# Two 16-head cross attentions regrouped by half heads with the softmax division after the value product, and norm inverse roots on GpSimd

**Profiler page.** How to read it: one execution, slowest core, us unless ns; L and a number is a source line. 1 busy time by engine, 2 the same in 40 slices (tenths; PEclk the granted TensorE clock), 3 DMA queues, 4 the chain that set the end, 5 groups by cost and what they waited for, 6 DMA issues and landing times. The chain is left out here.

```text
span 621.3 us, 8870 instructions
## 1 busy us (share of the span) xinstructions
PE 482.0 (78%) x3148; PEld 326.0 (52%) x3150; DVE 422.4 (68%) x1240; ACT 278.1 (45%) x627; POOL 114.6 (18%) x65
## 2 busy tenths in 40 slices
PE   5555858899718978998998987767848899785866
PEld 3334644344405557687786786424435347564635
DVE  4658951999682368869779786549964576569553
ACT  2347624465313745483673542247732332254331
POOL 1005523555280000000000000168600000101000
PEclk9767985999856789999999998879975899976769
DMA  8500000000000000000000000000010000000001
GB/s 333 225 0 2 1 1 0 1 2 1 2 1 1 1 1 0 1 2 1 1 2 1 1 1 2 0 1 2 1 36 1 0 1 1 1 1 1 1 1 34
DMA packets 5055, 10.27 MB, mean 17 GB/s; under 512 B 530, under 2 KB 3730, under 8 KB 4628
## 3 DMA queue, kind: packets, MB, share of 16 engines
q1 hardware_dynamic: 5012, 9.71, 4.2%
HBM read 9.19 MB, written 0.52 MB: 16 GB/s over the span
## 5 line engine op out<-in xcount | busy, mean ns | idle before, releaser
L938 PE MATMUL bank<-HT,pack 128*128 128x256 f32 x128 | 41.1, 417 | 9.4 <-DVE scratch L972 4.9
L215 PE MATMUL bank<-pack,H 128*128 128x128 f32 x56 | 16.7, 436 | 36.7 <-DVE H L202 36.5
L1299 POOL TENSOR_TENSOR KT<-scratch 128x512 f32<-128x512 f32 x2 | 2.5, 1265 | 216.7 <-DVE scratch L1290 216.7
L1030 DVE TENSOR_REDUCE rowmax<-bank 128x8 f32<-128x512 f32 x32 | 22.0, 686 | 26.6 <-PE bank L1151 26.4
L1177 PE MATMUL bank<-scratch,probsT 128*128 128x128 f32 x256 | 35.2, 282 | 1.8 <-ACT probsT L1227 1.1
L1177 PEld LDWEIGHTS bank<-scratch,probsT 128*128 128x128 f32 x256 | 32.7, 194 | 6.9 <-issue 3.7
L753 ACT ACTIVATE probs<-probs 128x512 f32<-128x512 f32 x32 | 19.6, 630 | 35.1 <-DVE probs L802 35.1
L797 DVE TENSOR_REDUCE rowmax<-bank 128x8 f32<-128x512 f32 x32 | 20.8, 683 | 20.7 <-PE bank L649 20.7
L1151 PE MATMUL bank<-KBD,scratch 128*128 128x128 f32 x256 | 33.8, 275 | 0.0
L215 PEld LDWEIGHTS bank<-pack,H 128*128 128x128 f32 x56 | 9.6, 178 | 45.1 <-issue 31.0
L1233 ACT COPY QT<-bank 128x256 f32<-128x256 f32 x32 | 11.9, 373 | 46.0 <-PE bank L1159 46.0
(11 more groups left out here) (322 smaller groups left out, 1232.4 us busy)
## 6 DMA issues: line engine op xcount, KB each, us to landing
pack<-in_pack SPq DMA_DIRECT2D x1, 2048.0 KB, 10.8
pack<-in_pack SPq DMA_DIRECT2D x1, 1736.0 KB, 15.3
pack<-in_pack SPq DMA_DIRECT2D x1, 1163.5 KB, 18.2
pack<-in_pack SPq DMA_DIRECT2D x1, 576.5 KB, 5.3
X<-in_x SPq DMA_DIRECT2D x1, 512.0 KB, 4.4
ctxT<-in_ctxt SPq DMA_DIRECT2D x1, 512.0 KB
pack<-in_pack SPq DMA_DIRECT2D x1, 512.0 KB, 11.6
QT<-in_ctx SPq DMA_DIRECT2D x1, 512.0 KB
```

Source lines behind the costliest of these rows:

```text
L215: ins = pe.transpose(bank[banks[t // 4]][:, P * (t % 4):P * (t % 4) + P], src(t), ident)
L938: ins = pe.matmul(out[:, 0:2 * P], W("e_k" if kind == "K" else "e_q", P * i, P), HT[:, 2 * P * q:2 * P * q + 2 * P], start=True, stop=True)
L1030: o.link(v.tensor_reduce(m, scores, AX.X, ALU.max))
```

**Starting point.**

| what | value |
|---|---|
| median of three runs | 621.99 us |
| profiled execution: its own time, and its span | 623.08 us, 621.3 us |
| TensorE matmul, weight load | 482.0 us (78%), 326.0 us (52%) |
| VectorE | 422.4 us (68%) |
| ScalarE | 278.1 us (45%) |
| GpSimd | 114.6 us (18%) |
| mean granted TensorE clock | 0.879 of full speed |

**Task.**

```python
def _layernorm(x, axis=-1, eps=1e-05):
    m = jnp.mean(x, axis=axis, keepdims=True)
    v = jnp.var(x, axis=axis, keepdims=True)
    return (x - m) / jnp.sqrt(v + eps)

def _L1_xattn_ref(...):                 # 16 heads of 8, 64 queries and 64 keys in each of 16 batches
    scores = einsum('bhqd,bhkd->bhqk', Q, K) * scale + bias     # bias: slope of the head times distance
    e = jnp.exp(scores - jnp.max(scores, axis=-1, keepdims=True))
    attn = e / (1.0 + jnp.sum(e, axis=-1, keepdims=True))
    out = einsum('bhqk,bhkd->bhqd', attn, V)
    return out.transpose(0, 2, 1, 3).reshape(b, q_len, DIM) @ W_o.T

def _L2_xattn_ref(...):                 # same sizes; q and k get a rotary embedding
    attn = jax.nn.softmax(einsum('bhqd,bhkd->bhqk', q, k) * SCALE, axis=-1)
    return (attn @ v).transpose(0, 2, 1, 3).reshape(B, T_q, DIM) @ Wo.T

x = x + tanh(g_xattn[0]) * _L0_xattn_ref(_layernorm(x), ctx, ...)
x = x + tanh(g_ffn[0])   * _L0_ffn_ref(_layernorm(x), ...)
x = x + tanh(g_xattn[1]) * _L1_xattn_ref(_layernorm(x), ctx, ctx, ...)
x = x + tanh(g_ffn[1])   * _L1_ffn_ref(_layernorm(x), ...)     # its router has a layernorm too
x = x + tanh(g_xattn[2]) * _L2_xattn_ref(_layernorm(x), ctx, ...)
x = x + tanh(g_ffn[2])   * _L2_ffn_ref(_layernorm(x), ...)
x = x + tanh(g_xattn[3]) * _L3_xattn_ref(ctx, _layernorm(x), ...)
x = x + tanh(g_ffn[3])   * _L3_ffn_ref(_layernorm(x), ...)
```

**Change tried.** In both attentions the spread keys keep only 8 head slots: rows 0 to 63 carry heads 0 to 7 and rows 64 to 127 heads 8 to 15, and a score product contracts over 64 rows. GpSimd writes all of them, for all 8 tiles, and ScalarE none. In cross1 the bias of the second half is added by VectorE, that of the first half still by an identity product. The scores come ahead of the transposes in TensorE's slot, and the transposes take the exponentials undivided. The sums come from eight more products with columns of ones (and a one-row product for the 1 in the denominator of cross1); VectorE then takes a 128x128 reciprocal and multiplies the output by it. Each pipeline is one slot shorter. All eleven norms take the inverse root on GpSimd, by an addition and a power of -0.5, and VectorE's reciprocal goes.

```diff
+RING_Q, RING_V = 8, 5
-RING_K, RING_Q, RING_V = 4, 8, 5
-POOL_HEADS = 12
...
-                order.link(v.reciprocal(rstd[:, 4 * j:4 * j + 4], rstd[:, 4 * j:4 * j + 4]))
...
-        def norm_scalar(a, n):
+        def norm_pool(g, n):
             for j in range(2):
-                a.wait_ge(var_ready, 2 * n + j + 1)
-                a.activation(rstd[:, 4 * j:4 * j + 4], MV[:, 4 * j:4 * j + 4, 1], ACT.Sqrt, bias=W("eps"))\
-                    .then_inc(std_ready, 1)
+                half = slice(4 * j, 4 * j + 4)
+                g.wait_ge(var_ready, 2 * n + j + 1)
+                g.tensor_scalar(shifted[:, half], MV[:, half, 1], EPS, None, ALU.add).then_inc(own_pool, 1)
+                g.wait_ge(own_pool, 2 * n + j + 2)
+                g.tensor_tensor(rstd[:, half], shifted[:, half], minus_half[:, 0:4], ALU.pow).then_inc(std_ready, 1)
+            g.wait_ge(std_ready, 2 * n + 2)
...
-        lead_s, lead_n, lead_t, lead_pv, lead_out = 2, 3, 4, 5, 6
+        lead_s, lead_t, lead_pv, lead_out = 2, 3, 4, 5
...
         def attend_tensor(pe, A):     # scores, now first in the slot
-                    for half in range(2):
-                        if g > 0:
-                            pe.wait_ge(a_sub, 2 * (g - 1) + half + 1)
-                        if A.biased:
-                            pe.matmul(bank[S_BANK[half]][:, :], ident,
-                                      bias1[:, i, 8 * half:8 * half + 8, :].rearrange("p h k -> p (h k)"),
-                                      start=True, stop=False)
-                        for b in range(2):
-                            ins = pe.matmul(bank[S_BANK[half]][SEQ * b:SEQ * b + SEQ, :],
-                                            QT[:, q0 + SEQ * b:q0 + SEQ * b + SEQ],
-                                            A.keys[:, g % RING_K, b, 8 * half:8 * half + 8, :]
-                                            .rearrange("p h k -> p (h k)"), start=not A.biased, stop=True)
-                        ins.then_inc(a_s, 1)
+                    pe.wait_ge(a_kbd, g + 1)
+                    if g > 0:
+                        pe.wait_ge(a_sub, 2 * g - 1)
+                    if A.biased:
+                        pe.matmul(bank[S_BANK[0]][:, :], ident,
+                                  bias1[:, i, 0:8, :].rearrange("p h k -> p (h k)"), start=True, stop=False)
+                    if g > 0:
+                        pe.wait_ge(a_sub, 2 * g)
+                    for b in range(2):
+                        for half in range(2):
+                            rows = slice(SEQ * half, SEQ * half + SEQ)
+                            ins = pe.matmul(bank[S_BANK[half]][SEQ * b:SEQ * b + SEQ, :],
+                                            QT[rows, q0 + SEQ * b:q0 + SEQ * b + SEQ],
+                                            A.keys[rows, i, b].rearrange("p h k -> p (h k)"),
+                                            start=not A.biased or half == 1, stop=True)
+                            if b == 1:
+                                ins.then_inc(a_s, 1)
...
+                    if A.biased:      # behind the value products
+                        pe.matmul(bank[O_BANK][:, P:2 * P], W("ones", rows=1), W("ones", rows=1),
+                                  start=True, stop=False)
+                    for j in (0, 2, 4, 6, 1, 3, 5, 7):
+                        at = 1024 * (g % 2) + P * j
+                        ins = pe.matmul(bank[O_BANK][V_COLS * (j // 2):V_COLS * (j // 2 + 1), P:2 * P],
+                                        W("sum_cols", V_COLS * (j % 2), V_COLS), PTB[:, at:at + P],
+                                        start=(j % 2 == 0 and not A.biased), stop=(j % 2 == 1))
...
         def attend_scalar(a, A):
-                    for h in range(POOL_HEADS, HEADS):
-                        ins = a.mul(A.keys[:, g % RING_K, :, h, :], keys, W("head_rows", h, 1))
-                    ins.then_inc(a_kbd[1], 1)
...
-                    a.copy(OTB[:, P * (g % 2):P * (g % 2) + P], bank[O_BANK][:, 0:P]).then_inc(a_ots, 1)
...
         def attend_vector(v, o, A):
-                    for half in range(2):
-                        v.wait_ge(a_exp, 2 * g + half + 1)
-                        v.tensor_reduce(sums[half], probs[:, 8 * half:8 * half + 8], AX.X, ALU.add)\
-                            .then_inc(a_sum, 1)
...
-                            o.link(v.tensor_scalar(sums[half], sums[half], 1.0, None, ALU.add))
-                        v.reciprocal(sums[half], sums[half]).then_inc(a_inv, 1)
...
-                    v.tensor_scalar(r, sums[0], gated, None, ALU.mult).then_inc(a_r, 1)
...
-                    v.scalar_tensor_tensor(probs[:, 8:16], probs[:, 8:16], gated,
-                                           sums[1][:, :, None].to_broadcast([P, 8, SEQ]), ALU.mult, ALU.mult)\
-                        .then_inc(a_norm[1], 1)
...
+                        if A.biased and half == 1:
+                            o.link(v.tensor_tensor(scores, scores, bias1[:, i, 8:16, :], ALU.add))
                         v.tensor_reduce(m, scores, AX.X, ALU.max).then_inc(a_max, 1)
...
+                    v.reciprocal(inverse, bank[O_BANK][:, P:2 * P]).then_inc(a_inv, 1)
...
+                    v.tensor_tensor(OTB[:, P * (g % 2):P * (g % 2) + P], bank[O_BANK][:, 0:P], inverse, ALU.mult)\
+                        .then_inc(a_ots, 1)
...
         def attend_pool(gp, A):
-                    shape = [P, 2, POOL_HEADS, SEQ]
+                shape = [P, 2, PAIRS_H, SEQ]
...
-                    gp.tensor_tensor(probs, probs, r[:, :, None].to_broadcast([P, 8, SEQ]), ALU.mult)\
-                        .then_inc(a_norm[0], 1)
```

More of the change, by code:

```diff
@@ L54 @@
     ("pk_group", 32), ("pk_mean", P), ("pk_down", P), ("pk_up", P),
-    ("a1_q", P), ("a1_k", P), ("a1_v", P), ("a1_o", P), ("head_rows", HEADS),
+    ("a1_q", P), ("a1_k", P), ("a1_v", P), ("a1_o", P), ("sum_cols", 2 * V_COLS), ("head_rows", PAIRS_H),
     ("r_w1", AE_HID), ("r_g", 1), ("r_b", 1), ("r_w2", AE), ("prio", AE),
@@ L99, in build @@
         CT = sb("ctxT", TOKENS)
-        KBD = sb("KBD", RING_K * 2 * HEADS * SEQ)
+        KBD = sb("KBD", TILES * 2 * PAIRS_H * SEQ)
         SCR = sb("scratch", 16384)
@@ L112, in build @@
         rstd = sb("rstd", TILES)
+        shifted = sb("var_eps", TILES)
+        minus_half = sb("minus_half", 4)
         rowmax = sb("rowmax", HEADS)
@@ L134, in build @@
         Ct = QT[:, :].rearrange("p (t d) -> p t d", t=TILES)
-        KBDu = KBD[:, :].rearrange("p (u b h k) -> p u b h k", u=RING_K, b=2, h=HEADS)
+        KBDu = KBD[:, :].rearrange("p (u b h k) -> p u b h k", u=TILES, b=2, h=PAIRS_H)
         VMu = VM[:, :].rearrange("p (u b j c) -> p u b j c", u=RING_V, b=2, j=PAIRS_H)
@@ L148, in build @@
         layer_end = sem("layer_end")
-        own_vector = sem("own_vector")
+        own_vector, own_pool = sem("own_vector"), sem("own_pool")
         gate_ready = sem("gate_ready")
@@ L591, in build @@
         a_proj, a_q, a_k, a_v = sem("a_proj"), sem("a_q"), sem("a_k"), sem("a_v")
[L592 to L596, removed]
+        a_kbd, a_s, a_max, a_sub, a_exp = sem("a_kbd"), sem("a_s"), sem("a_max"), sem("a_sub"), sem("a_exp")
+        a_t, a_pv, a_inv, a_ots, a_out, a_x = (sem("a_t"), sem("a_pv"), sem("a_inv"), sem("a_ots"), sem("a_out"),
+                                               sem("a_x"))
         a_pt = [sem("a_pt0"), sem("a_pt1")]
-        a_pv, a_ots, a_out, a_x = sem("a_pv"), sem("a_ots"), sem("a_out"), sem("a_x")
         rope_q, rope_k = sem("rope_q"), sem("rope_k")
-        lead_s, lead_n, lead_t, lead_pv, lead_out = 2, 3, 4, 5, 6
+        lead_s, lead_t, lead_pv, lead_out = 2, 3, 4, 5
         class Attention:
@@ L608, in __init__ @@
                 self.rope, self.biased, self.keys = rope, biased, keys
-        spread_keys = SCR[:, 0:8192].rearrange("p (u b h k) -> p u b h k", u=RING_K, b=2, h=HEADS)
+        spread_keys = SCR[:, 0:8192].rearrange("p (u b h k) -> p u b h k", u=TILES, b=2, h=PAIRS_H)
         cross1 = Attention(0, 2, "a1_q", "a1_k", "a1_v", "a1_o", biased=True, keys=spread_keys)
@@ L614, in build @@
         S_BANK, PT_BANK, O_BANK, PJ_BANK, Y_BANK = (0, 1), (2, 3), 4, (5, 6), 7
+        inverse = SCR[:, 8192:8192 + P]
         def attend_tensor(pe, A):
             for s in range(A.n + lead_out + 1):
-                i = s - lead_t
-                if 0 <= i < A.n:
-                    g = A.first + i
-                    for half in range(2):
-                        pe.wait_ge(a_norm[half], g + 1)
-                        if g > 0:
[L625 to L629, removed]
                 i = s - lead_s
@@ L636, in attend_tensor @@
                         pe.wait_ge(a_q, g + 1)
-                    pe.wait_ge(a_kbd[0], g + 1)
-                    pe.wait_ge(a_kbd[1], g + 1)
+                    pe.wait_ge(a_kbd, g + 1)
                     q0 = P * (g % RING_Q)
+                    if g > 0:
[3 more added lines that the diff above has]
```

(129 more changed lines are left out.)

**Outcome.** New time over old: 0.9614, so faster.

The change takes the kernel from 621.75 to 597.83 us (medians of four runs each; the ratio is 0.9614, with a 95% interval of 0.9585 to 0.9644). The profiled execution of the kernel after took 598.47 us, with a span of 596.6 us against 621.3.

What follows compares the result with a forecast made beforehand. The prediction took VectorE and TensorE both to bound cross1, TensorE alone afterwards, with VectorE dropping from cross2's bound. Cross1 12 us, cross2 6 and the norms some 8 made 26 us: 622 becomes 596 us, range 582 to 611.

Steps and rivals of the forecast that it cites:

- the norms: Eleven norms: inverse root moved to GpSimd saves about 0.8 us each, some 8 us with the table reloads.
- the attentions: Cross1 and cross2: the changed attentions give 12 us and 6 us, counted at 18 together.
- VectorE and TensorE both bound cross1: Cross1: VectorE busy 57.2 and TensorE 56.1 of 66 us; after the change TensorE sets the slot.
- those additions: Cross1: VectorE loses the additions of one, counted as 15.9 us of work.
- half the bias: Cross1: TensorE loses half of the 19.7 us of bias products, about 10 us.
- half the scores: Cross1: TensorE loses half of the 18.4 us of scores, about 9, if half-row products run side by side.
- 8 for the sums: Cross1: TensorE gains sum products of about 6.1 us and the one-row product of about 2, 8 more.
- fill, drain and fewer waits: Cross1: shorter fill and drain and fewer waits raise the gain from 11 us to 12.
- the half-row products run side by side: Scores in both attentions: products on two row halves overlap, saving TensorE about 9 us in each; shown by no row.
- VectorE drops from the bound in cross2: Cross2: TensorE loses about 9 us and gains 6; slot gives 4 us, shorter pipeline 2, so 6 us.
- an addition and a power on GpSimd: Norms: perhaps 0.6 us together, replacing a 1.28 us table load and the reciprocal; about 0.8 us gained a norm.
- the reciprocal takes 0.3 to 1.2 us: Attention tiles: VectorE's new 128x128 reciprocal put at 0.3 to 1.2 us a tile.

**Why the prediction was right, and where its terms were not.**

The forecast of 596 us met 597.83, and by luck so closely, as a sum of terms that erred in opposite directions: the norms, counted at 8 us, gave nothing, and the attentions, counted at 18, gave 24.8. That the attentions carry a gain, and that products on two halves of the rows run beside each other, was right as a mechanism.

The main cause of the gain is that the two dense attentions became shorter, cross1 from 82.7 to 67.0 us and cross2 from 68.0 to 59.0; with the norms alone put back on ScalarE the kernel took 596.9 us, the same as with the whole change. The parts, from runs that put one after another back (the first step is not split further):

| step | cross1, us | cross2, us |
|---|---|---|
| kernel before | 82.7 | 68.0 |
| division behind the value product, keys of 8 heads written by GpSimd alone, new order of scores and subtractions, one slot less | 78.0 (-4.8) | 62.2 (-5.8) |
| half of the bias added by VectorE | 71.5 (-6.5) | 62.2 |
| score products over half rows, beside each other | 67.0 (-4.6) | 59.0 (-3.2) |

The claims of the forecast, one by one:

- That VectorE and TensorE both bound cross1, and after the change TensorE alone: right for the kernel after. Two reductions a slot that nobody reads, 1.27 us on VectorE, left cross1's slot at 6.13 us; a product of 1.02 us more on TensorE, the second half of the bias, made it 6.98. Before, VectorE held it and TensorE stood close below: in the kernel before without its addition of 1 the slots fell by 0.64 us each, to 7.0 or less, with TensorE's work unchanged, although the small instruction's wait for GpSimd's 2.77 us product only moved to a later one. The forecast added up those additions as 15.9 us of work; about 14 us of it was this wait.
- That half the bias is worth about 10 us and half the scores about 9, less 8 for the sums: right as TensorE's busy time (10.2 and 8.8 less, 9.1 more), mis-sized as time of the stage. Put back alone, the bias cost 6.0 us and the scores 4.6, since the first two slots have room for them and the full ones give only 0.86 and 0.85 us each. What the forecast counted at 1 us, fill, drain and fewer waits, was worth as much: the division's move, with what came along with it, gave 4.8 us in cross1 while its middle slot even grew, from 7.6 to 7.8 us, because the first subtraction came 3.2 us sooner and the next two slots no longer ran at VectorE's pace.
- That the half-row products run side by side: right. The eight records of one tile's scores took 1.09 us, and 1.94 us with the products put back over all 128 rows. The Trainium skill, TensorEngine Tiling (Array Packing), section "Key Properties", says that tiles of the array can run in parallel; the trace agrees with 1.09 us for four products in four tiles.
- That VectorE drops from the bound in cross2: wrong. VectorE's full slot fell from 5.07 us to 4.16 but still has no gap, and the two reductions that nobody reads made it 5.35. TensorE is just as full there: score products over all 128 rows made the slot 4.92 us. The stage gave 9.0 us instead of the 6 forecast, 5.5 of them between the first tile's subtraction and the last one's, 2.5 ahead of them and 1.0 behind.
- That an addition and a power on GpSimd take perhaps 0.6 us against a table load of 1.28, so 0.8 us a norm and some 8 us with the reloads: this step failed. No row of the kernel before showed the 0.6 us. The two take 0.23 and 1.04 us. From the variance to the first scaling it is 1.92 us, against 2.29 with a table load, so such a norm gains 0.37 us, and where no load was needed (0.96 us) it loses 0.96. Only at the router's norm, where ScalarE was behind with other work, did it gain more, 3.9 us. That ten of eighteen table loads go brought nothing that could be seen in the time.
- That the reciprocal takes 0.3 to 1.2 us: it took 0.95. In cross1 it lies in VectorE's slack; in cross2 it is nearly a quarter of the slot, but slots without it take 4.09 us instead of 4.16, so it costs next to nothing there either.

**What to carry to other kernels.**

Busy time taken from the engine that sets a pipeline's slot need not come back as time of the stage: here 8.8 us less of busy score products gave 4.6 us over eight tiles, since the pipeline's first slots had room and the full ones gave 0.85 us each. Read which engine has no gap in a stage's slot, stage by stage: the same change left one attention to TensorE alone, and in the other TensorE, VectorE and the round between them came within about 0.1 us of each other, so that work added to either lengthened it. A tiny instruction whose mean is many times its median (0.99 us against 0.14) was here a wait in disguise, and leaving it out only handed the wait to a later one of its kind, since the other engine's instruction stayed where it was.

**What was not expected of the hardware.**

- GpSimd's power takes 1.04 us for four columns of 128 rows, where its addition of a constant takes 0.23.
- VectorE's reciprocal of 128x128 from the accumulation banks takes 0.95 us, its subtraction of 128x512 from them 0.69: about five and a half times as long an element, if fixed costs are left aside (0.95/128 against 0.69/512 us).
- Two reductions more a slot on VectorE, which nobody waits for, lengthened cross1 by 5.0 us though its middle slots didn't change: 1.2 us in the last slot and 3.8 behind it. TensorE waited four times between 145 and 151 us, 1.40 us at most, and from 150 us on its granted clock was at the lower of its two levels, 1.2 instead of 2.4 GHz; in the kernel after it waited 0.86 and 1.08 us at that place and stayed at the higher level until 158 us. The rows by stretch, of that run and of the kernel after at the same place:

```profile
150.00:161.00 11.00, 7.87 (x107) 5.43 (x106) 4.40 (x10) 0.59 (x1) 0.00 (x0) 0.50 0.01 1
```

```profile
148.00:157.00 9.00, 5.38 (x112) 3.69 (x110) 5.06 (x11) 1.69 (x3) 0.00 (x0) 1.00 0.01 2
```

About as much of TensorE's work takes 7.87 us there instead of 5.38.
